# A new order at both ends of an eight-core two-layer kernel: transposes before gate products, the last head's copy on VectorE, the last row stored by tiles

## The chip, the cores and the metric

One Trainium2 chip, all eight of its cores. Each core computes two of the sixteen batch rows on its own; the cores exchange nothing. The metric is the device time in microseconds (us) of the slowest core. On a core, TensorE (PE) does matrix products and transposes into PSUM, VectorE (DVE) and ScalarE (ACT) read PSUM, GpSimd (POOL) works on SBUF alone, and SyncE (SP) issues most of the loads and the stores.

## The reference

Two adaLN layers on x [16, 256, 128], float32. Cut to what matters:

```python
mod = (silu(L0_c) @ L0_wmod).reshape(16, 6, 1, 128)          # sa, ca, ga, sb, cb, gb
h = layernorm(x) * (1 + ca) + sa
x = x + ga * scan_layer(h)       # g = sigmoid(h @ Wg + bg); h_t = (1-g) h_(t-1) + g x_t; @ Wout + bout
h = layernorm(x) * (1 + cb) + sb
x = x + gb * choose_layer(h)     # argmax mask over 8 groups of 64, gathered two-layer MLP
mod = (silu(L1_c) @ L1_wmod)...
h = layernorm(x) * (1 + ca) + sa
x = x + ga * attention(h)        # 16 heads of 64, rotary, causal softmax, output product
h = layernorm(x) * (1 + cb) + sb
x = x + gb * low_rank_gelu(h)    # U1 V1, gelu, U2 V2, bias
```

## The kernel before

The kernel is written engine by engine: each engine has its own program, run in the order in which it is written, and semaphores (`then_inc`, `wait_ge`) tie them together. There is no scheduler. A core holds its 2 rows (row 0 and row 1) as four tiles of 128 tokens, `x[:, tile, :]`; row r has tiles 2r and 2r+1. The four sublayers are called SCAN, CHOOSE, ATTEND and GELU.

**The beginning.** SP issues the loads in the order row 0 of x, SCAN's modulation weights (`wmod`), row 1 of x, mask weights and so on; ACT issues the small ones (`cT`, `wg`, `bg`, then `bout` and `bias`), POOL issues `ident` and `woutT`. PE runs `keep_warm` (L864), matrix products on a constant tile `filler` whose results nobody reads, until the silu of the conditions is there. Then come SCAN's `modulation_products` (L848), its `gate_products` (L857), one filler product, the two transposes `to_d_major` of row 0 (L869), two fillers, and `find_z` (L888), the gate's logits of row 0, which needs `hT` of row 0. Behind `find_z(0)` stand `scan_bias(0)` (L892, waits for `bout`), the product m1 x m2 (L966), and `scan_out(0)` (L898), which waits for VectorE's scan (L401). VectorE normalises row 0 (`xn`, L327), then waits for row 1 of x and takes its statistics (L309), and only then adds the modulation of row 0 (`modT` L357, `hT` L335). Later, in CHOOSE, it computes `gated_input(1)` (`gh`, L396, of row 1's scan) ahead of `modulate(CHOOSE, 0)` (`hT`, L335), for which PE's `find_logits` (L907) waits.

**The middle.** Sixteen units u (eight pairs of heads of each row) of attention: projections L1051, scores L1067, `turn(u)` (transposes L1079 of the exponentials of two heads, and L1084 of the inverse sums), `weigh(u)` L1099, `project_out(u)` L1125. ACT copies the transposed heads from PSUM to SBUF with `turned_to_sbuf` (L776), one copy of 128x512 for each of the two heads, and `weigh(u)` waits for both.

**The end.** In the last unit, `turn(UNITS - 1)` has `project_out(UNITS - 3)` between its transposes of heads and those of the inverse sums. Then `weigh` and `project_out` of the last two units, and GELU: `up` (L1021), gelu on ACT (L831), `down` (L1029). Row 0's `down` is already split around row 1's transposes: two chunks before, two behind. `down` of row 1 accumulates four chunks c into both token tiles j of one PSUM bank. VectorE adds both tiles to x in one instruction (L571), and SP stores the row (L294), 128 KB, and waits for the stores to land (L58).

Of the kernel before, what the change touches and what calls it, by code (L numbers as in the profile page):

```python
# [42 lines left out]
DOWN_Y = (6, 5)  # L43
# [12 lines left out]
def program(nc, a, out):  # L56
    ctx = ExitStack()
    with ctx:  # L58
# [147 lines left out]
        def nth(name, sublayer):  # L206
# [10 lines left out]
            sem(f"attend_{n}") for n in ("qk_ps", "swapped", "turned_cos", "turned_sin", "added_by_dve", "added_by_pool"))  # L217
        oT_ps, oT_out, y_add = (sem(f"attend_{n}") for n in ("oT_ps", "oT", "y_add"))
# [49 lines left out]
        def _(sp):  # L268
# [23 lines left out]
            for r in range(ROWS):  # L292
                sp.wait_ge(each["x"][r], nth("x", GELU))
                sp.dma_start(out[:, r * NT:(r + 1) * NT, :], row_tiles(r)).then_inc(s_out, 16)  # L294
            sp.wait_ge(s_out, 16 * ROWS)
# [9 lines left out]
        def _(dve):  # L305
# [113 lines left out]
            normalise(SCAN, 0)  # L419
            dve.wait_ge(s_x[1], 16)  # L420
            find_stats(SCAN, 1)
            modulations(slice(SCAN, SCAN + 1))
            modulate(SCAN, 0, bank[0][:, 0:T])
# [9 lines left out]
            normalise(CHOOSE, 0)  # L433
            gated_input(1)
            modulate(CHOOSE, 0, bank[4][:, 0:T])
# [100 lines left out]
            for u in range(UNITS - 1):  # L536
# [22 lines left out]
                if u == UNITS - 3:  # L559
                    modulate(GELU, 0, bank[0][:, 0:T])  # L560
            scale_heads(UNITS - 2)
# [16 lines left out]
            for r in range(ROWS):  # L578
                add_gated(GELU, r, bank[DOWN_Y[r]][:, 0:T])
# [118 lines left out]
        def _(act):  # L698
# [110 lines left out]
            for u in range(UNITS):  # L809
# [14 lines left out]
                turned_to_sbuf(u, 1)  # L824
# [10 lines left out]
            for r in range(ROWS):  # L835
                gelus(r)

        @block.tensor
        def _(pe):
# [37 lines left out]
            keep_warm(5, 8)  # L877
            pe.wait_ge(silu_done, 1)
            modulation_products(SCAN)
            gate_products(SCAN, 7, 0)  # L880
            keep_warm(5, 1)
            pe.wait_ge(s_ident, 16)
            to_d_major(SCAN, 0, halves(bank[0]))
            keep_warm(5, 2)
# [81 lines left out]
            pe.matmul(bank[5][:, :], m1T[:, :], m2_bias[:, :], start=True, stop=True).then_inc(m12_ps, 1)  # L966
            pe.wait_ge(s_scan_w, 16)
# [56 lines left out]
            def down(r, chunks=range(FC)):  # L1024
                pe.wait_ge(uv2_gate_in, r + 1)
                for c in chunks:
                    pe.wait_ge(L[GELU]["act"][r], c + 1)
                    for j in range(NT):
                        last = pe.matmul(bank[DOWN_Y[r]][:, j * P:(j + 1) * P], hid[:, r, c, j * P:(j + 1) * P],  # L1029
                                         uv2_gated[:, r, c, :], start=(c == 0 and j == 0), stop=(c == FC - 1),  # L1030
                                         skip_group_check=True)
# [38 lines left out]
            def turn(u):  # L1070
# [9 lines left out]
                if u == UNITS - 1:  # L1080
                    project_out(u - 2)
# [166 lines left out]
```

## Time and profile before

| what | value |
|---|---|
| time, median of 3 runs | 125.18 us (125.13 to 125.64) |
| the profiled execution's own time | 125.64 us |
| its span (core 4, the slowest) | 123.8 us |
| spans of the eight cores | 121.7 to 123.8 us |
| mean granted TensorE clock | 0.999 to 1.000 (rounded, of each core) |
| PE busy | 113.9 us, 92% of the span |
| DVE, ACT, POOL busy | 86.9, 70.3, 63.8 us |
| chain that ended last, by engine | PE 73%, DVE 10%, ACT 5%, DMA 5%, issue 3% |

The time holds 1.8 us more than the span of the slowest core. A row of the timeline gives the start in us from the core's first instruction, the duration, the engine, the line, what is written from what, the number of instructions, and in brackets the idle time ahead of them and what ended it. A float32 product shows as two instructions. Instructions of PE are pipelined: the start of the next one tells more than the end of the last. The eight cores run the same program, but their loads land at different times, so several cores are shown.

### The profile page before, as it was taken

The page shows a single profiled execution, that of the slowest core. Times are in us where ns is not written, and L with a number is a line of the kernel's source. Part 1 is how long each engine was busy: PE and PEld are TensorE (multiplying, and loading weights), DVE is VectorE, ACT ScalarE, POOL GpSimd, SP SyncE. Part 2 cuts the span into 40 slices and gives each one's busy share as a digit, 9 for nine tenths or more (in the row PEclk, how much of TensorE's full clock was granted, in tenths as well). Part 3 has the DMA queues.
Part 4 walks back from the last instruction along what each step waited for, and adds up shares of the span by engine and source line. Part 5 has one row for each costly group of instructions (what it writes and reads, how often), then busy time and mean ns, then how long its engine had stood idle before and what let it go on. Part 6 is the DMA issues. An engine that isn't in the chain of part 4 may idle for free.

```text
span 123.8 us, 2508 instructions; the slowest of 8 cores (121.7 to 123.8 us)
## 1 busy us (share of the span) xinstructions
PE 113.9 (92%) x761; PEld 83.6 (68%) x762; DVE 86.9 (70%) x348; ACT 70.3 (57%) x219; POOL 63.8 (52%) x68
## 2 busy tenths in 40 slices
PE   5998989998999699899999999999999998989891
PEld 1454666764685396676786787687678666678890
DVE  6544878656699969896778669869768796744411
ACT  3224180564135726956955865775695594995350
POOL 4234170352446983788497866498489572000400
DMA  3598999200000000000000000000000000000011
GB/s 77 95 236 151 279 351 330 105 5 0 0 0 0 3 0 5 0 0 5 0 0 5 0 0 0 5 0 3 3 0 0 5 0 0 0 0 8 0 42 42
DMA packets 3741, 5.44 MB, mean 44 GB/s; under 512 B 1134, under 2 KB 2671, under 8 KB 3728
## 3 DMA queue, kind: packets, MB, share of 16 engines
q1 hardware_dynamic: 3086, 5.02, 13.0%
q10 hardware_dynamic: 578, 0.13, 1.7%
q0 software_dynamic: 64, 0.13, 0.5%
q8 instruction: 6, 0.10, 0.3%
q14 instruction: 7, 0.06, 0.1%
HBM read 5.02 MB, written 0.26 MB: 43 GB/s over the span
## 4 chain that ended last, share of the span: by engine, by line
PE 73%; DVE 10%; ACT 5%; DMA 5%; issue 3%; SPq 1%; POOL 1%; DVEq 0%; ACTq 0%
PE bank L1051 10%; PE bank L1099 9%; PE bank L1067 9%; PE bank L1079 7%; PE bank L1037 6%; PE bank L1125 6%; DMA x<-in_x_dram 5%; PE bank L946 3%; PE bank L922 3%; PE bank L1084 3%; PE bank L1029 2%; PE bank L869 2%; PE bank L907 2%; PE bank L917 2%; ACT turned L776 1%
## 5 line engine op out<-in xcount | busy, mean ns | idle before, releaser
L641 POOL TENSOR_TENSOR rope_b<-rope_s,rope_tab 128x512 f32<-128x512 f32 x16 | 20.4, 1273 | 16.5 <-DVE rope_s L460 14.4
L650 POOL TENSOR_TENSOR qk<-rope_a,rope_b 128x512 f32<-128x512 f32 x15 | 19.1, 1276 | 1.2
L588 POOL TENSOR_TENSOR rstd<-var_eps,minus_half 128x2 f32<-128x2 f32 x8 | 5.9, 742 | 25.6 <-DVE var_eps L320 25.5
L776 ACT ACTIVATE turned<-bank 128x512 f32<-128x512 f32 x32 | 17.4, 595 | 2.2 <-PE bank L1084 2.0
L1051 PE MATMUL bank<-hT,w_attn 128*128 128x256 f32 x64 | 16.5, 381 | 0.0
L1067 PE MATMUL bank<-qk 64*128 64x128 f32 (+1 forms) x128 | 14.8, 350 | 1.2 <-ACT val L802 1.2
L785 ACT ACTIVATE probs<-bank,nmax 128x256 f32<-128x256 f32 x32 | 15.4, 481 | 0.0
L481 DVE CUSTOM_DVE_ANT_0 bank<-bank,causal 128x256 f32<-128x256 f32 x32 | 14.9, 466 | 0.0
L1099 PE MATMUL bank<-turned,val 128*64 128x256 f32 (+1 forms) x128 | 13.9, 338 | 0.8 <-ACT turned L776 0.8
L783 ACT ACTIVATE probs<-bank,nmax 128x128 f32<-128x128 f32 x32 | 11.8, 368 | 3.1 <-DVE nmax L481 3.1
L1099 PEld LDWEIGHTS bank<-turned,val 128*64 128x64 f32 x128 | 8.0, 136 | 8.1 <-issue 5.9
L1079 PE MATMUL bank<-ident,probs 128*128 128x128 f32 x96 | 13.1, 273 | 0.0
L1067 PEld LDWEIGHTS bank<-qk 64*128 64x128 f32 x128 | 8.4, 186 | 6.7 <-issue 3.8
L797 ACT ACTIVATE val<-bank 128x256 f32<-128x256 f32 x12 | 4.6, 382 | 14.5 <-PE bank L1037 14.5
L1051 PEld LDWEIGHTS bank<-hT,w_attn 128*128 128x128 f32 x64 | 11.1, 190 | 1.5 <-issue 0.5
L460 DVE STREAM_SHUFFLE rope_s<-bank 128x512 f32<-128x512 f32 x16 | 11.7, 729 | 0.0
L1079 PEld LDWEIGHTS bank<-ident,probs 128*128 128x128 f32 x96 | 11.0, 141 | 0.1
L479 DVE CUSTOM_DVE_ANT_0 bank<-bank,causal 128x128 f32<-128x128 f32 x32 | 9.5, 297 | 2.1 <-PE bank L1067 1.9
L463 DVE TENSOR_TENSOR rope_a<-bank,rope_tab 128x512 f32<-128x512 f32 x16 | 10.8, 674 | 0.0
L1037 PE MATMUL bank<-w_attn,hT 128*128 128x256 f32 (+1 forms) x28 | 10.5, 458 | 0.0
L508 DVE TENSOR_TENSOR oT<-bank,turned 128x256 f32<-128x256 f32 x16 | 6.7, 420 | 2.4 <-PE bank L1099 2.4
L460 DVE LOAD_MASK_SELECT rope_s<-bank x16 | 0.2, 14 | 11.4 <-PE bank L1051 11.2
(119 smaller groups left out, 223.5 us busy)
## 6 DMA issues: line engine op xcount, KB each, us to landing
w_attn<-in_w_attn_dram SPq DMA_DIRECT2D x3, 512.0 KB, 6.8
wmod<-in_wmod_dram SPq DMA_DIRECT2D x4, 192.0 KB, 7.1
w<-in_w_dram SPq DMA_DIRECT2D x2, 256.0 KB, 7.7
rope_tab<-in_rope_dram SPq DMA_DIRECT2D x1, 512.0 KB, 8.0
woT<-in_woT_dram SPq DMA_DIRECT2D x1, 512.0 KB, 9.2
x<-in_x_dram SPq DMA_DIRECT2D x2, 128.0 KB, 4.3
out_dram<-x SPq DMA_DIRECT2D x2, 128.0 KB, 1.7
m_bias<-in_m_bias_dram SPq DMA_DIRECT2D x1, 130.0 KB
```

The lines of the kernel that those rows point to most:

```text
L460: dve.stream_shuffle(rope_s[:, u % 2, :], project_bank(u)[:, :], SWAP).then_inc(swapped, 1)
L481: dve.tensor_tensor_reduce(s[:, P:3 * P], s[:, P:3 * P], causal[:, :], -1.0, FAR, ALU.add, ALU.min, nmax[:, h % 4, 1:2]).then_inc(nmax_don ...
L641: pool.tensor_tensor(rope_b[:, u % 2, :], rope_s[:, u % 2, :], rope_tab[:, 2:4, :].rearrange("p a t -> p (a t)"), ALU.mult)\
L650: pool.tensor_tensor(qk[:, u % QK_DEPTH, :], rope_a[:, u % 2, :], rope_b[:, u % 2, :], ALU.add)\
L776: act.activation(turned[:, h % 4, :], turn_bank(u, side)[:, :], ACT.Copy).then_inc(turned_out, 1)
L783: act.activation(probs[:, h % 4, 0:P], s[:, 0:P], ACT.Exp, bias=nmax[:, h % 4, 0:1], scale=-1.0, accum_out=rsum[:, h % 4, 0:1])
L785: act.activation(probs[:, h % 4, P:3 * P], s[:, P:3 * P], ACT.Exp, bias=nmax[:, h % 4, 1:2], scale=-1.0, accum_out=rsum[:, h % 4, 1:2]).th ...
L1037: return pe.matmul(psum, hT[:, r, tok], w_attn[:, 2, cols], start=True, stop=True)
L1051: last = pe.matmul(project_bank(u)[:, i * T:(i + 1) * T], w_attn[:, i, cols], hT[:, r, :], start=True, stop=True)
L1067: last = pe.matmul(score_bank(h)[:, at], pair[:, queries], pair[:, keys], start=True, stop=True)
L1079: pe.transpose(turn_bank(u, side)[:, cols], probs[:, h % 4, cols], ident[:, :])
L1099: last = pe.matmul(weigh_bank(u)[side, kt * P:T], val[:, t, kt, head * DH:(head + 1) * DH], turned[:, h % 4, 2 * kt * P:(2 + kt) * P], sta ...
```

## The change

At the beginning, on PE: nine fillers in place of eight ahead of the modulation products; row 0's transposes come ahead of the gate products, and one filler (in place of one and two) stands between them and `find_z(0)`; a new filler into bank 1 stands between the product m1 x m2 and `scan_out(0)`. On VectorE: the modulation of row 0 comes ahead of row 1's statistics (and of the wait for row 1's load), and `modulate(CHOOSE, 0)` ahead of `gated_input(1)`.

At the end: the last head is copied by VectorE (behind `invert(UNITS - 1)`, ahead of `scale_heads(UNITS - 2)`), ACT copies one head of the last unit; `weigh(UNITS - 1)` waits for both. `project_out(UNITS - 3)` moves from inside `turn(UNITS - 1)` to behind it. `down` of row 1 writes its tile 0 to bank 5 and its tile 1 to bank 7, signals each, VectorE adds each on its own, SP stores the first (64 KB), ACT the second (64 KB).

```diff
-DOWN_Y = (6, 5)
+DOWN_Y = ((6, 6), (5, 7))
@@ sync
-            for r in range(ROWS):
-                sp.wait_ge(each["x"][r], nth("x", GELU))
-                sp.dma_start(out[:, r * NT:(r + 1) * NT, :], row_tiles(r)).then_inc(s_out, 16)
-            sp.wait_ge(s_out, 16 * ROWS)
+            sp.wait_ge(each["x"][0], nth("x", GELU))
+            sp.dma_start(out[:, 0:NT, :], row_tiles(0)).then_inc(s_out, 16)
+            sp.wait_ge(each["x"][last_row], nth("x", GELU))
+            sp.dma_start(out[:, TILES - NT:TILES - 1, :], x[:, TILES - NT:TILES - 1, :]).then_inc(s_out, 16)
+            sp.wait_ge(s_out, 16 * (ROWS + 1))
@@ vector, beginning
             normalise(SCAN, 0)
+            modulations(slice(SCAN, SCAN + 1))
+            modulate(SCAN, 0, bank[0][:, 0:T])
             dve.wait_ge(s_x[1], 16)
             find_stats(SCAN, 1)
-            modulations(slice(SCAN, SCAN + 1))
-            modulate(SCAN, 0, bank[0][:, 0:T])
@@
-            gated_input(1)
             modulate(CHOOSE, 0, bank[4][:, 0:T])
+            gated_input(1)
@@ vector, end
+            dve.wait_ge(turned_ps, 2 * UNITS)
+            dve.tensor_copy(turned[:, (2 * UNITS - 1) % 4, :], turn_bank(UNITS - 1, 1)[:, :]).then_inc(last_turned, 1)
@@
-            for r in range(ROWS):
-                add_gated(GELU, r, bank[DOWN_Y[r]][:, 0:T])
+            add_gated(GELU, 0, bank[DOWN_Y[0][0]][:, 0:T])
+            dve.wait_ge(each["biased"][last_row], nth("biased", GELU))
+            for j in range(NT):
+                i = last_row * NT + j
+                dve.wait_ge(each["y"][last_row], nth("y", GELU) + j)
+                dve.tensor_tensor(x[:, i, :], x[:, i, :], bank[DOWN_Y[last_row][j]][:, j * P:(j + 1) * P], ALU.add)\
+                   .then_inc(each["x"][last_row], 1)
@@ scalar
-                turned_to_sbuf(u, 1)
+                if u < UNITS - 1:
+                    turned_to_sbuf(u, 1)
@@
+            act.wait_ge(each["x"][last_row], nth("x", GELU) + 1)
+            act.dma_start(out[:, TILES - 1, :], x[:, TILES - 1, :]).then_inc(s_out, 16)
@@ tensor, beginning
-            keep_warm(5, 8)
+            keep_warm(5, 9)
             pe.wait_ge(silu_done, 1)
             modulation_products(SCAN)
+            pe.wait_ge(s_ident, 16)
+            to_d_major(SCAN, 0, halves(bank[0]))
             gate_products(SCAN, 7, 0)
             keep_warm(5, 1)
-            pe.wait_ge(s_ident, 16)
-            to_d_major(SCAN, 0, halves(bank[0]))
-            keep_warm(5, 2)
@@
+            keep_warm(1, 1)
             pe.wait_ge(s_scan_w, 16)
             scan_out(0)
@@ tensor, end: turn, weigh and the order of the last units
-                if u == UNITS - 1:
-                    project_out(u - 2)
@@
-                pe.wait_ge(turned_out, 2 * u + 2)
+                pe.wait_ge(turned_out, 2 * u + (1 if u == UNITS - 1 else 2))
+                if u == UNITS - 1:
+                    pe.wait_ge(last_turned, 1)
@@
             turn(UNITS - 1)
+            project_out(UNITS - 3)
             weigh(UNITS - 2)
```

PE at the beginning, before, from the first fillers to `scan_out(0)`:

```order
L864 MATMUL bank5<-filler 128x512 x8
L848 MATMUL bank6<-silu,wmod 128x2 x2
L857 MATMUL bank7<-wmod,silu 128x128 x2
L864 MATMUL bank5<-filler 128x512
L869 MATMUL bank0<-ident,xn 128x128 x2
L864 MATMUL bank5<-filler 128x512 x2
L888 MATMUL bank2<-hT,wg 128x256
L892 MATMUL bank4<-bout,ones 128x256
L966 MATMUL bank5<-m2_bias,m1T 128x512
L898 MATMUL bank4<-woutT,scanned 128x128 x2
```

And after (L881 is the transposes, L869 now the gate products, L899 `find_z`):

```order
L876 MATMUL bank5<-filler 128x512 x9
L860 MATMUL bank6<-silu,wmod 128x2 x2
L881 MATMUL bank0<-ident,xn 128x128 x2
L869 MATMUL bank7<-wmod,silu 128x128 x2
L876 MATMUL bank5<-filler 128x512
L899 MATMUL bank2<-hT,wg 128x256
L903 MATMUL bank4<-bout,ones 128x256
L977 MATMUL bank5<-m2_bias,m1T 128x512
L876 MATMUL bank1<-filler 128x512
L909 MATMUL bank4<-woutT,scanned 128x128 x2
```

Of the eleven fillers ahead of `find_z(0)` ten are left, the transposes stand one place earlier, and one filler stands ahead of `scan_out(0)`.

VectorE where CHOOSE of row 0 meets the scan of row 1, before:

```order
L357 TENSOR_SCALAR modT<-bank6 128x2 x2
L327 TENSOR_SCALAR xn<-x,mean_var,rstd 128x128 x2
L396 TENSOR_TENSOR gh<-g,hT 128x256
L335 TENSOR_SCALAR hT<-bank4,modT 128x256
L401 SCALAR_TENSOR_TENSOR scanned<-keep,gh 128x256
```

And after:

```order
L359 TENSOR_SCALAR modT<-bank6 128x2 x2
L329 TENSOR_SCALAR xn<-x,mean_var,rstd 128x128 x2
L337 TENSOR_SCALAR hT<-bank4,modT 128x256
L398 TENSOR_TENSOR gh<-g,hT 128x256
L403 SCALAR_TENSOR_TENSOR scanned<-keep,gh 128x256
```

`hT` and `gh` have changed places.

PE in the last units of attention, before (bank 4 and 5 hold unit 14, bank 0 and 3 unit 15):

```order
L1084 MATMUL bank5<-ident,inv_wide 128x128
L1079 MATMUL bank0<-ident,probs 128x128 x3
L1079 MATMUL bank3<-ident,probs 128x128 x3
L1125 MATMUL bank7<-woT_gated,oT 128x128 x2
L1084 MATMUL bank0<-ident,inv_wide 128x128
L1084 MATMUL bank3<-ident,inv_wide 128x128
L1099 MATMUL bank6<-turned,val 64x256 x2
L1099 MATMUL bank6<-turned,val 64x128 x2
L1099 MATMUL bank4<-turned,val 64x256 x2
L1099 MATMUL bank4<-turned,val 64x128 x2
```

And after:

```order
L1094 MATMUL bank5<-ident,inv_wide 128x128
L1091 MATMUL bank0<-ident,probs 128x128 x3
L1091 MATMUL bank3<-ident,probs 128x128 x3
L1094 MATMUL bank0<-ident,inv_wide 128x128
L1094 MATMUL bank3<-ident,inv_wide 128x128
L1137 MATMUL bank7<-woT_gated,oT 128x128 x2
L1111 MATMUL bank6<-turned,val 64x256 x2
L1111 MATMUL bank6<-turned,val 64x128 x2
L1111 MATMUL bank4<-turned,val 64x256 x2
L1111 MATMUL bank4<-turned,val 64x128 x2
```

The output product of unit 13 now stands behind both transposes of the inverse sums.

## Rows read from the trace of the kernel before

**Rows 1.** Spans of three of the eight cores, with the mean granted clock.

```profile
core 3: 122.6 us, clock 1.000
core 4: 123.8 us, clock 1.000
core 6: 123.6 us, clock 0.999
```

**Rows 2.** Timeline of core 4, beginning: start us, us, instruction [idle before <-releaser].

```profile
7.78 0.48 DVE L309 BATCH_NORM_STATS2 stats<-x 128x6 f32<-128x128 f32 x2 [2.02 <-DMA x<-in_x_dram]
...
9.12 1.19 PE L888 MATMUL bank<-hT,wg 128*128 128x256 f32 x2 [0.16 <-DVE hT L335]
```

**Rows 3.** Timeline of core 6, beginning, PE and DVE.

```profile
1.45 3.59 PE L864 MATMUL bank<-filler 128*128 128x512 bf16 x8 [1.45 <-DVE filler L404]
...
5.09 0.98 PE L848 MATMUL bank<-silu,wmod 128*128 128x2 f32 x4
...
5.63 0.60 DVE L327 TENSOR_SCALAR xn<-x,mean_var,rstd 128x128 f32<-128x128 f32 x2 [0.84 <-POOL rstd L588]
5.93 1.20 PE L857 MATMUL bank<-wmod,silu 128*128 128x128 f32 x4
...
6.93 0.63 PE L864 MATMUL bank<-filler 128*128 128x512 bf16 x1
...
7.36 0.63 PE L869 MATMUL bank<-ident,xn 128*128 128x128 f32 x2
...
8.11 0.54 DVE L335 TENSOR_SCALAR hT<-bank,modT 128x256 f32<-128x256 f32 x1 [0.35 <-PE bank L869]
...
8.80 1.19 PE L888 MATMUL bank<-hT,wg 128*128 128x256 f32 x2
...
11.97 0.68 PE L898 MATMUL bank<-woutT,scanned 128*128 128x128 f32 x4 [0.22 <-DVE scanned L401]
```

**Rows 4.** Timeline of core 3, where `bout` landed late.

```profile
9.52 0.67 PE L892 MATMUL bank<-bout,ones 128*128 128x256 f32 x2 [0.45 <-DMA bout<-in_bout_dram]
...
11.06 0.68 PE L898 MATMUL bank<-woutT,scanned 128*128 128x128 f32 x4
```

**Rows 5.** Timeline of core 4, CHOOSE of row 0.

```profile
16.61 0.38 PE L869 MATMUL bank<-ident,xn 128*128 128x128 f32 x2
...
16.92 0.43 DVE L396 TENSOR_TENSOR gh<-g,hT 128x256 f32<-128x256 f32 x1 [0.54 <-ACT g L719]
...
17.26 0.54 DVE L335 TENSOR_SCALAR hT<-bank,modT 128x256 f32<-128x256 f32 x1
...
17.86 1.98 PE L907 MATMUL bank<-m,hT 128*128 128x512 f32 x4 [0.52 <-DVE hT L335]
```

**Rows 6.** Timeline of core 4, the last two units of attention.

```profile
108.91 0.44 DVE L492 STREAM_SHUFFLE inv_wide<-inv 128x256 f32<-128x256 f32 x1
...
109.27 0.61 PE L1125 MATMUL bank<-woT_gated,oT 128*128 128x128 f32 x4
...
109.71 0.38 PE L1084 MATMUL bank<-ident,inv_wide 128*128 128x128 f32 x2
110.02 1.08 ACT L776 ACTIVATE turned<-bank 128x512 f32<-128x512 f32 x2 [0.23 <-PE bank L1084]
...
111.25 0.87 PE L1099 MATMUL bank<-turned,val 128*64 128x256 f32 x8 [0.36 <-ACT turned L776]
```

**Rows 7.** Timeline of core 4, the last product and the last add.

```profile
119.27 1.95 PE L1029 MATMUL bank<-uv_gated,hid 128*128 128x128 f32 x16
121.25 0.42 DVE L571 TENSOR_TENSOR x<-x,bank 128x256 f32<-128x256 f32 x1 [3.17 <-PE bank L1029]
```

**Rows 8.** Issues of DMAs: out<-in engine op xcount, KB each, us to landing.

```profile
out_dram<-x SPq DMA_DIRECT2D x2, 128.0 KB, 1.7
```

**Rows 9.** Stretches of core 4's last us: length, busy times, PEclk, DMA share, GB/s.

```profile
122.50:123.00 0.50, 0.00 (x0) 0.00 (x0) 0.00 (x0) 0.00 (x0) 0.00 (x0) 1.00 0.77 260
```

**Rows 10.** Groups by shape, DVE: the nearest to a 128x512 copy from PSUM.

```profile
L463 DVE TENSOR_TENSOR rope_a<-bank,rope_tab 128x512 f32<-128x512 f32 x16 | 10.8, 674 | 0.0
```

More of the change, by code:

```diff
@@ L217, in program @@
             sem(f"attend_{n}") for n in ("qk_ps", "swapped", "turned_cos", "turned_sin", "added_by_dve", "added_by_pool"))
+        last_turned = sem("attend_last_head_turned")
         oT_ps, oT_out, y_add = (sem(f"attend_{n}") for n in ("oT_ps", "oT", "y_add"))
@@ L433, in _ @@
             normalise(CHOOSE, 0)
+            modulate(CHOOSE, 0, bank[4][:, 0:T])
             gated_input(1)
-            modulate(CHOOSE, 0, bank[4][:, 0:T])
             scan(1)
@@ L1028, in down @@
                     for j in range(NT):
-                        last = pe.matmul(bank[DOWN_Y[r]][:, j * P:(j + 1) * P], hid[:, r, c, j * P:(j + 1) * P],
-                                         uv2_gated[:, r, c, :], start=(c == 0 and j == 0), stop=(c == FC - 1),
-                                         skip_group_check=True)
-                if c == FC - 1:
-                    last.then_inc(each["y"][r], 1)
+                        last = pe.matmul(bank[DOWN_Y[r][j]][:, j * P:(j + 1) * P], hid[:, r, c, j * P:(j + 1) * P],
+                                         uv2_gated[:, r, c, :], start=(c == 0 and (j == 0 or r == last_row)),
+                                         stop=(c == FC - 1), skip_group_check=True)
+                        if c == FC - 1 and (j == NT - 1 or r == last_row):
+                            last.then_inc(each["y"][r], 1)
             def project_v(r, psum, tok, cols):
```

## The prediction

> **What bounds the kernel now.** I read the spans of the cores first, then the chain of waits of two cores, then the timeline at the two places that the diff touches. TensorE is busy for 92% of the span and the chain lies on it for 73%, so a gain must shorten TensorE's own sequence or a wait that stands in it. The slowest cores are 4 and 6; core 3 is 1.2 us behind core 4 [rows 1]. Between the two places that change, TensorE works without longer gaps, so an advance at the beginning should pass through to the end, if no load stands in its way. The loads of the attention are issued long before they are needed, and nothing of their order changes.
>
> At the beginning two different things end the wait for the first gate product `find_z(0)`. On core 4 VectorE sat 2.02 us until row 1 of x had landed, at 7.78, and only then made row 0's `hT`; `find_z` started at 9.12 [rows 2]. This is work for row 0 held up by a load for row 1. On core 6 there was less of that: TensorE itself ran fillers, modulations, gates, filler, transposes, two fillers one after another, and `find_z` started at 8.80, 0.15 behind `hT`, which ended at 8.65 and had waited for the transposes [rows 3].
>
> **The beginning, on core 6.** All starts are from rows 3. Eight fillers from 1.45, each 0.43 apart (the spacing of 6.93 and 7.36), leave TensorE free at 4.88; the modulations started at 5.09. Nine leave it free at 5.30: 0.21 later. From the modulations' start to that of the gates are 0.84, so 6.14 in place of 5.93. The transposes need `xn`, ready at 6.23: they start at about 6.28 in place of 7.36. They occupy one spacing of 0.43, the gates 1.00 (5.93 to 6.93), the filler 0.43: `find_z` can start at 6.28 + 0.43 + 1.00 + 0.43 = 8.14. `hT` is then no longer in the way: the transposes end at 6.91 and `hT` 0.54 and a little after, at about 7.6. Gain: 8.80 - 8.14 = 0.66. The new filler ahead of `scan_out(0)` costs 0.43 at most, at the clock of these rows, and half of it at the full clock; TensorE idled 0.22 there waiting for the scan [rows 3]. I take it as hidden, and 0.2 as what it costs if it is not.
>
> On core 4 the same sum gives a start near 8.1 (its `xn` is earlier than core 6's, its modulations the same), against 9.12 [rows 2]: 1.0. So core 4 gains more than core 6 and the two end close together; core 6, which gains least, decides. VectorE's statistics of row 1 move behind `hT` and still end before `gh` of row 0 is due; POOL's work for row 1 stays where it was, behind its own wait for `bg`; ACT's copies of the gates come about 0.8 later than before and still ahead of the sigmoid of row 0. These I cost at nothing.
>
> **CHOOSE of row 0.** `find_logits` waited 0.52 for `hT`, which started at 17.26; the transposes had ended at 16.99, but `gh` of row 1, released by ACT, went first, at 16.92 [rows 5]. With `hT` first it starts at 17.05: gain 0.21, taken as 0.2. The scan of row 1 behind it starts some 0.3 later; its product has a second and more until it is due, behind 1.98 of logits [rows 5]. What is late next is VectorE's search for the largest logit, by a few hundredths; TensorE has other products meanwhile. Bounds 0 and 0.21.
>
> **The last unit.** `weigh` of unit 15 started at 111.25 after 0.36 of waiting for ACT, which copied its two heads one after another from 110.02 to 111.10 [rows 6]. After the change the inverse sums are transposed without the output product ahead: 0.44 earlier (109.27 to 109.71), but not before the shuffle ends at 109.35. Both copies then start near 109.8, on two engines. VectorE's copy I take as 0.67, that of the multiply of the same shape [rows 10]; ACT's is 0.54. Both are done by 110.5. TensorE has 0.44 of output product and 0.87 of `weigh` of unit 14 to do meanwhile: shuffle end 109.35, inverse sums 0.3, output product 0.44, `weigh` 0.87 give about 110.97 for the next `weigh`, against 111.25: gain 0.28. Bounds: 0.1, if the two copies take twice as long together, and 0.36, the whole wait. `project_out` is moved, not shortened. VectorE is idle where its copy goes; behind it waits only `scale_heads` of unit 14, which needs the `weigh` that is still running then.
>
> The split of row 0's `down` around row 1's transposes, which the change is also named after, is there before as well. It costs and gives nothing.
>
> **The last store.** Sixteen products from 119.27, then one add of 0.42 from 121.25, ready at 121.67 [rows 7]. Tile 0 is now complete two products, 0.2, earlier; its add (0.30, by the two 128x128 operations in 0.60 of rows 3) fits ahead of the second tile's, which starts about 121.27 and ends at 121.57. Gain 0.1. The store took 1.7 from issue to landing for 128 KB [rows 8], and the bytes moved within the half us from 122.5, 260 GB/s of it [rows 9]. Each half has 64 KB; if time goes with bytes half of that is saved, 0.25, if it goes with the number of pieces, which stays, nothing. I take 0.2. Together 0.3, bounds 0.0 (a dearer issue from ACT eats it) and 0.4.
>
> By the Trainium skill (DMA: Bandwidth & Descriptors, "Anatomy of one DMA") a transfer costs a fixed part and bytes over 436 GB/s; halving 128 KB would then save 0.15, an estimate from that page, and the sum below would be 0.05 smaller. The same page ("Issuing engines are not separate DMA queues") says that issuing from a second engine saves only the sequencer's time; no row of the kernel before has two stores in flight.
>
> **The sum.** Core 6: 0.66 + 0.2 + 0.28 + 0.3 = 1.44, span 123.6 to 122.2. Core 4: 1.0 + 0.2 + 0.28 + 0.3 = 1.8, span 123.8 to 122.0. The profiled execution goes from 125.64 to about 124.0. It lies 0.46 above the median of 125.18, with its slowest core one whose row 1 came late; an ordinary execution gains what core 6 does: 125.18 - 1.44 = 123.7. Own range of this case: 123.2 to 124.2.
>
> **Rivals.**
>
> A, a late small load takes the gain of the beginning. On core 3 TensorE waited 0.45 for `bout` after `find_z`, until 9.52, and `scan_out` followed straight behind the next product at 11.06, with no wait for the scan [rows 4]. There an earlier `find_z` gives nothing and the new filler costs its 0.2. Such a core gains 0 to -0.2, then 0.2 + 0.28 + 0.3: 0.6 to 0.8. Core 3 would end near 122.0, hardly below core 6's 122.2. If `bout` is late on the slowest core in most executions, the time is 124.4 to 124.6. For it: the load is issued by ACT behind others. Against it: on core 6 no row shows such a wait.
>
> B, the clock rises earlier on the slow cores. `find_z` took 1.19 on cores 4 and 6 [rows 2, 3], the bias product of the same shape 0.67 on core 3 [rows 4]: 1.2 GHz there, 2.4 GHz here. On both slow cores TensorE had paused between fillers and modulations, 0.2 on core 6 [rows 3]; the ninth filler closes that. If the slow cores reach 2.4 GHz by 7 us, they save another 0.5 and more, and the loads bind next: 122.9.
>
> C, slower. The order now has a hole that the gates used to fill: between the modulations and the transposes TensorE waits for `xn`. It is 0.14 on core 6, and longer where row 0 lands late. If the clock stays at 1.2 GHz for it through the stretch paced by TensorE, the four products of 1.98 [rows 5] and the four of their shape ahead of them cost nearly 2 us each more at worst, some 2.2 for one such set with the products around it: 123.7 + 2.2 = 125.9. It decides from the point where the slowest core is still at 1.2 GHz at about 14 us. Against it: more fillers come before, and a pause of 0.2 did not keep core 6 down beyond 11.97, where the four products took 0.68.
>
> D, the parts do not add up: the advance meets a wait in the middle, or the ends give their lower bounds. Then 0.1 to 0.5 in all, 124.9.
>
> **Chances.** Forecast 0.60, A 0.22, B 0.08, D 0.06, C 0.04. The range 123.0 to 124.6 holds the forecast, nearly all of A and a part of B. A measurement of this kernel tells 0.5%, 0.6 us, from no change; the border is 124.55. Faster: 0.60 + 0.08 and 0.14 of A, 0.82. Same: 0.08 of A and D, 0.14. Slower: 0.04.
>
> **What would show it.** `find_z(0)` starts near 8.1 on cores at the low clock, behind a filler and not behind `hT`; row 1's statistics no longer stand ahead of `hT`. If `bout` has a wait, A. `find_logits` of row 0 waits about 0.3 in place of 0.52. The wait of `weigh` for ACT's copy is gone and the copy on VectorE takes near 0.67. The last add ends 0.1 after the last product sooner than now, and the store lands within 1.5 of its issue. The prediction fails if the landing of loads differs between executions by more than the gain, or if a wait of about a us appears between 30 and 108 us.

## The result and the profile after

The changed kernel took 124.62 us in the median of 8 executions (123.41 to 127.5), the kernel before, on the same chip and between them, 125.43 us (8 executions). The ratio is 0.9875, with a 95% interval of 0.983 to 0.992: faster by 1.6 us, at least by 1.0. Ratios here compare undisturbed executions alone, while the medians of all executions hold the disturbed ones too. Over all executions the gain is 0.8 us here and 0.7 in a second session (124.77 against 125.49), whose ratio was 0.9917 (0.987 to 0.996). Both intervals hold the forecast, 123.7 from 125.18 or 0.988.

The profiled execution took 124.14 us, 1.50 less than that of before. The slowest cores of the two executions differ, and so do the landings of their loads. So all eight cores are read in both, over the same six stretches of TensorE's program, all in us, each the mean of eight cores:

| stretch | before | changed | difference |
|---|---|---|---|
| start to `find_z(0)` | 8.30 | 7.60 | -0.70 |
| `find_z(0)` to `find_logits(0)` | 8.37 | 8.50 | +0.13 |
| `find_logits(0)` to the last unit's transposes of heads | 90.76 | 90.76 | 0.00 |
| those to the first product of `up` | 4.58 | 4.21 | -0.37 |
| `up` to the last `down` of row 1 | 6.08 | 6.08 | 0.00 |
| last `down` of row 1 to the end of the span | 4.58 | 4.40 | -0.18 |
| span | 122.66 | 121.54 | -1.12 |

The middle is the same to 0.01 us: what is gained at the beginning arrives at the end in full. The first stretch of the end has the same length on every core (4.20 or 4.21 against 4.57 or 4.58); the last one is 4.32 to 4.55 against 4.53 to 4.65. The cores differ above all in the beginning, and in these two executions the slowest core is one with a late beginning.

Which of its two levels TensorE's clock had at `find_z` is read from the duration of `find_z` itself: 0.67 or near it at 2.4 GHz, 1.06 to 1.19 at 1.2 GHz. (The granted clock of a stretch shows 1.00 there even on cores whose products ran at half speed.) In both executions six cores were at 2.4 GHz and two at 1.2. Compared like with like, `find_z` starts 0.68 earlier on the six (8.08 to 7.40) and 0.75 earlier on the two (8.96 to 8.21).

Spans of three cores of the changed kernel, with the mean granted clock, for [rows 1]; core 0 is the slowest:

```profile
core 0: 122.3 us, clock 1.000
core 4: 120.8 us, clock 1.000
core 6: 121.5 us, clock 1.000
```

**Beginning, core 0.** Timeline of the changed kernel, PE (start, duration, instruction, idle before it and what ended it), for [rows 2, 3, 5]:

```profile
5.26 0.85 PE L860 MATMUL bank<-silu,wmod 128*128 128x2 f32 x4
6.65 0.69 PE L881 MATMUL bank<-ident,xn 128*128 128x128 f32 x2 [0.53 <-DMA ident<-in_ident_dram]
7.13 1.06 PE L869 MATMUL bank<-wmod,silu 128*128 128x128 f32 x4
7.99 0.63 PE L876 MATMUL bank<-filler 128*128 128x512 bf16 x1
8.41 1.06 PE L899 MATMUL bank<-hT,wg 128*128 128x256 f32 x2
...
16.89 1.12 PE L918 MATMUL bank<-m,hT 128*128 128x512 f32 x2 [0.37 <-DVE hT L337]
```

`find_z` stands behind a filler, as forecast, at 8.41. That is 0.27 later than the 8.14 of the prediction, since the transposes now meet the load of `ident` with 0.53 of waiting, where the most that a core of the kernel before waited for it was 0.16. On core 2, also at 1.2 GHz and with no such wait, `find_z` starts at 8.00. `find_logits` waits 0.37 for `hT` in place of 0.52.

The same view of core 6, where `find_z` and the product m1 x m2 wait for small loads:

```profile
7.61 0.70 PE L899 MATMUL bank<-hT,wg 128*128 128x256 f32 x2 [0.63 <-DMA bg<-in_bg_dram]
8.14 0.59 PE L903 MATMUL bank<-bout,ones 128*128 128x256 f32 x2
9.50 1.12 PE L977 MATMUL bank<-m_bias,m1T 128*128 128x512 f32 x2 [0.76 <-DMA m_bias<-in_m_bias_dram]
```

And of core 1, where a part of `wmod` lands late:

```profile
14.50 0.61 PE L860 MATMUL bank<-silu,wmod 128*128 128x2 f32 x4 [0.55 <-DMA wmod<-in_wmod_dram]
```

Over the eight cores TensorE waits for a load six times between 4 and 18 us, 3.34 us together, or 0.42 per core; before it was three times and 0.77 (0.16 for `ident`, 0.45 for `bout` [rows 4], 0.16 for `wmod`), 0.10 per core. In the second session's profile of the changed kernel it is eight times and 4.42, 0.55 per core, and there `bout` is the one that is late most often. Two of its four waits (cores 1 and 3 of that execution):

```profile
9.74 0.67 PE L903 MATMUL bank<-bout,ones 128*128 128x256 f32 x2 [1.11 <-DMA bout<-in_bout_dram]
8.89 0.67 PE L903 MATMUL bank<-bout,ones 128*128 128x256 f32 x2 [0.90 <-DMA bout<-in_bout_dram]
```

**Beginning, core 4**, which meets no late load on TensorE and is at 2.4 GHz (`find_z` 0.67). DVE, POOL and ACT in the same view:

```profile
6.80 0.38 ACT L723 ACTIVATE gate_raw<-bank 128x256 f32<-128x256 f32 x1 [3.07 <-PE bank L869]
...
7.27 1.09 POOL L602 TENSOR_SCALAR gate_raw<-gate_raw 128x256 f32<-128x256 f32 x1 [0.32 <-ACT gate_raw L723]
...
8.41 0.42 DVE L398 TENSOR_TENSOR gh<-g,hT 128x256 f32<-128x256 f32 x1 [0.55 <-ACT g L728]
8.44 0.66 POOL L605 TENSOR_SCALAR gate_sign<-gate_raw 128x256 f32<-128x256 f32 x1
...
8.94 0.70 DVE L403 TENSOR_TENSOR_SCAN scanned<-keep,gh 128x256 f32<-128x256 f32 x1
...
9.07 1.07 POOL L597 TENSOR_TENSOR rstd<-var_eps,minus_half 128x2 f32<-128x2 f32 x1
...
10.18 0.60 DVE L329 TENSOR_SCALAR xn<-x,mean_var,rstd 128x128 f32<-128x128 f32 x2 [0.23 <-POOL rstd L597]
```

This is a chain that the prediction left out. The gates come later from TensorE, so POOL's `gate_sign` comes later, so row 1's `rstd` behind it, so row 1's `xn`, and row 1's transposes start 3.72 after `find_z` (10.84 - 7.12), where the kernel before had 3.53 to 3.59 on most cores at 2.4 GHz.

**The last unit, core 0**, for [rows 6]:

```profile
108.43 0.44 PE L1094 MATMUL bank<-ident,inv_wide 128*128 128x128 f32 x2
108.71 0.61 PE L1137 MATMUL bank<-woT_gated,oT 128*128 128x128 f32 x4
108.91 0.69 DVE L564 COPY turned<-bank 128x512 f32<-128x512 f32 x1 [0.53 <-PE bank L1094]
109.25 1.52 PE L1111 MATMUL bank<-turned,val 128*64 128x256 f32 x16
```

All sixteen instructions of the two `weigh` run as one piece. The wait of 0.36 is gone, and the copy on VectorE takes 0.69 where the prediction had 0.67.

**The last store, core 0**, for [rows 7]; then the issues with KB and us to landing (the 128 KB are row 0's), for [rows 8], and the stretch with GB/s at its end, for [rows 9]:

```profile
117.93 1.95 PE L1041 MATMUL bank<-uv_gated,hid 128*128 128x128 f32 x16
119.76 0.49 DVE L587 TENSOR_TENSOR x<-x,bank 128x128 f32<-128x128 f32 x2 [3.02 <-PE bank L1041]
120.07 0.34 SPq L296 DMA_DIRECT2D out_dram<-x  x1
120.28 0.36 ACTq L848 DMA_DIRECT2D out_dram<-x  x1
```

```profile
out_dram<-x SPq DMA_DIRECT2D x1, 128.0 KB, 1.7
out_dram<-x SPq DMA_DIRECT2D x1, 64.0 KB, 1.6
out_dram<-x ACTq DMA_DIRECT2D x1, 64.0 KB, 1.6
```

```profile
121.00:121.50 0.50, 0.00 (x0) 0.00 (x0) 0.00 (x0) 0.00 (x0) 0.00 (x0) 1.00 0.81 236
```

The last add ends 2.32 after the last sixteen products begin (120.25 - 117.93), before 2.40 [rows 7]: 0.08. The halves land 1.6 after their issue on this core and 1.6 to 1.8 on the eight, the whole row took 1.7 or 1.8. Most of the last bytes still move within one half us.

### The profile page after: what moved, and what is told of

Read it like the earlier page. It is cut to its first block, busy times and chain, and to the rows that moved or that the text cites. A ratio compares the mean times of both kernels' runs of the same rounds, so it can differ in the third digit from the quotient of the medians.

```text
span 122.3 us, 2509 instructions; the slowest of 8 cores (120.8 to 122.3 us)
## 1 busy us (share of the span) xinstructions
PE 113.3 (93%) x761; PEld 84.0 (69%) x762; DVE 88.0 (72%) x350; ACT 69.9 (57%) x218; POOL 64.3 (53%) x68
## 4 chain that ended last, share of the span: by engine, by line
PE 78%; DVE 8%; DMA 4%; ACT 4%; issue 3%; POOL 1%; DVEq 0%; ACTq 0%; POOLq 0%
PE bank L1063 10%; PE bank L1111 10%; PE bank L1079 9%; PE bank L1091 8%; PE bank L1049 6%; PE bank L1137 6%; DMA ident<-in_ident_dram 4%; PE bank L957 3%; PE bank L1094 3%; PE bank L933 3%; PE bank L881 3%; PE bank L1041 2%; PE bank L869 2%; PE bank L918 2%; PE bank L928 2%
## 5 line engine op out<-in xcount | busy, mean ns | idle before, releaser
L785 ACT ACTIVATE turned<-bank 128x512 f32<-128x512 f32 x31 | 16.8, 595 | 2.0 <-PE bank L1094 1.8
L465 DVE TENSOR_TENSOR rope_a<-bank,rope_tab 128x512 f32<-128x512 f32 x16 | 10.8, 673 | 0.0
```

The costliest lines, as they stand in the source:

```text
L785: act.activation(turned[:, h % 4, :], turn_bank(u, side)[:, :], ACT.Copy).then_inc(turned_out, 1)
```

## The experiments

Twelve runs of eleven kernels, in three sessions. The kernel before ran beside each session (125.39, 125.49 and 125.50 us in the median of all executions). Stretches are means of the eight cores of the profiled execution; "falls" counts, over all executions of a kernel, the cores with a mean granted clock of 0.96 to 0.99, out of all core runs. The kernel before has 22 falls in 720.

| kernel | ratio (95%) | median of all, us | `find_z` | to `find_logits` | transposes to `up` | `down` to end | falls |
|---|---|---|---|---|---|---|---|
| beginning alone | 0.995 (0.991 to 0.999) | 126.46 | 7.65 | 9.04 | 4.58 | 4.57 | 8 / 96 |
| end alone | 0.998 (0.995 to 1.001) | 125.09 | 8.36 | 8.43 | 4.21 | 4.37 | 3 / 96 |
| row 1's statistics first | 0.999 (0.994 to 1.003) | 126.06 | 7.90 | 8.54 | 4.21 | 4.37 | 21 / 96 |
| one last store | 0.993 (0.991 to 0.996) | 124.59 | 7.65 | 8.55 | 4.20 | 4.59 | 5 / 96 |
| changed, both sessions | 0.988, 0.992 | 124.62, 124.77 | 7.60, 7.43 | 8.50, 8.57 | 4.21 | 4.40, 4.42 | 11 / 160 |
| `bg` apart | 0.988 (0.984 to 0.991) | 125.75 | 7.65 | 8.57 | 4.21 | 4.37 | 5 / 96 |
| gates first | 0.996 (0.993 to 0.998) | 124.88 | 7.96 | 8.44 | 4.21 | 4.38 | 12 / 96 |
| gates first, `bg` apart (two sessions) | 0.988, 0.990 | 124.27, 124.72 | 7.62, 7.80 | 8.33, 8.39 | 4.20, 4.21 | 4.40, 4.35 | 4 / 144 |
| VectorE's copy alone | 0.992 (0.989 to 0.995) | 124.39 | 7.55 | 8.48 | 4.29 | 4.41 | 3 / 56 |
| moved product alone | 0.993 (0.989 to 0.997) | 125.86 | 7.68 | 8.44 | 4.33 | 4.36 | 3 / 80 |
| CHOOSE as before | 1.009 (1.006 to 1.013) | 126.48 | 7.48 | 8.87 | 4.21 | 4.37 | 6 / 32 |

The ratios scatter by several tenths of a per cent between kernels whose stretches are alike, since each execution is set by its worst core. The stretch from the transposes to `up` repeats to 0.01 where nothing in it is changed, the last one lies within 4.35 to 4.42 where the end is as changed, so the terms of the end are read from them. Five of the variants have a median of all executions above that of the kernel before, the beginning alone by 1.1 us, though `find_z` starts earlier in each. The last column is a part of the reason, and the rivals below come back to it.

**Beginning alone, end alone.** The whole of the diff's beginning without its end, and the reverse:

```diff
 beginning alone: pe.begin, dve.begin, CHOOSE   as changed
-beginning alone: last head, project_out(13), last row's tiles
+                 as in the kernel before
 end alone: the reverse
```

> The whole new beginning with the end of before. Theory (the parts add, each changes only its own stretch): from the start to find_logits of row 0 the core is 0.7 to 1.0 us earlier, the stretch from the last unit's transposes of heads to the end of the span stays at 15.2 us, and the time is 0.9 us (0.7%) below before. Rival (loads bind the beginning): the start of find_z follows the landing of ident or bg, the cores differ by more than 1 us in it, and the time is only 0 to 0.5 us below before.

> The beginning of before with the whole new end. Theory: the stretch from the last unit's transposes of heads to the end of the span takes 14.7 us in place of 15.2 on every core, whatever the loads did, and the time is 0.6 us (0.45%) below before. Rival (the end is worth nothing, the gain is that of the beginning): 0.1 us or less.

By the ratios the beginning is worth 0.6 us and the end 0.3, against 0.9 and 0.6 expected; the beginning's rival, 0 to 0.5, is nearer. Over all executions, without the cores of the column on falls, the mean span of a core is 122.66 before, 122.14 with the beginning alone and 122.13 with the end alone: 0.52 and 0.53. Their sum is 1.05, near the 1.16 of both together (122.68 to 121.52, over both sessions of the changed kernel). Where no clock falls, the two halves add up. The end's stretch is 14.66 (4.21 + 6.08 + 4.37), as expected. The end alone leaves `find_z` where it was (8.36), the beginning alone leaves the end where it was (4.58 and 4.57).

In the profiled execution of the beginning alone the clock fell on three cores. Core 4, timeline and then stretches (busy times, PEclk third from the right):

```profile
6.64 0.41 PE L869 MATMUL bank<-ident,xn 128*128 128x128 f32 x2 [0.93 <-DVE xn L327]
...
7.86 1.09 PE L887 MATMUL bank<-hT,wg 128*128 128x256 f32 x2
9.73 1.19 PE L891 MATMUL bank<-bout,ones 128*128 128x256 f32 x2 [0.79 <-DMA bout<-in_bout_dram]
10.72 1.91 PE L965 MATMUL bank<-m_bias,m1T 128*128 128x512 f32 x2
...
19.11 1.12 PE L906 MATMUL bank<-m,hT 128*128 128x512 f32 x2 [0.37 <-DVE hT L335]
```

```profile
6.00:8.00 2.00, 1.21 (x8) 0.89 (x9) 1.46 (x7) 0.47 (x2) 0.19 (x1) 0.99 0.89 227
8.00:10.00 2.00, 1.22 (x3) 0.53 (x4) 0.96 (x5) 1.03 (x3) 1.92 (x3) 0.50 1.12 176
10.00:12.00 2.00, 2.00 (x4) 1.03 (x4) 1.58 (x5) 0.00 (x0) 0.90 (x2) 0.50 0.80 219
```

TensorE had 2.4 GHz, waited 0.93 for `xn` until 6.64, and its clock was 1.2 GHz from 8.0 on; the wait of 0.79 for `bout` came only after the fall. The product m1 x m2 then takes 1.91 in place of 1.02, and `find_logits` starts at 19.11, the core's span is 125.1. The fall stands behind the hole that the prediction's rival C names, the wait for `xn` which the gates used to fill. That the hole is its cause is not shown: in the same execution core 1 had no such hole, waited 0.58 for `wmod` until 14.79, and fell to 1.2 GHz near 16.9.

**Row 1's statistics first again, one last store again.**

```diff
 row 1's statistics first (vector)
+            dve.wait_ge(s_x[1], 16)
+            find_stats(SCAN, 1)
             modulations(slice(SCAN, SCAN + 1))
             modulate(SCAN, 0, bank[0][:, 0:T])
-            dve.wait_ge(s_x[1], 16)
-            find_stats(SCAN, 1)
 one last store: down of row 1 into one bank, one add, one store of 128 KB
```

> The changed kernel with one thing undone: VectorE again waits for row 1 of x and takes its statistics ahead of row 0's modulation. Theory: on cores where row 1 lands after 7 us find_z waits for hT and starts 1 us later than in the changed kernel, on the others it starts as there; time 0.3 to 0.8 us above the changed kernel. Rival (only TensorE's order counts): within 0.2 us of the changed kernel on every core.

> The changed kernel with the last row added and stored whole again (one bank, one add, one store of 128 KB by SyncE). Theory: from the last product's start to the end of the span 4.58 us as before in place of 4.37: 0.2 us above the changed kernel. Rival (the prediction's sum, 0.3): 0.3 us. Second rival (a store of half the size from each of two queues saves nothing beside the earlier add): 0.1 us.

With the statistics first `find_z` is 0.3 to 0.5 later in the mean, as the run's theory has it: on four cores it waits for `hT` again and starts at 8.10 to 8.69, on the other four it starts at 7.42 to 7.57 as in the changed kernel. Core 0 of that kernel:

```profile
7.02 0.49 DVE L311 BATCH_NORM_STATS2 stats<-x 128x6 f32<-128x128 f32 x2 [1.26 <-DMA x<-in_x_dram]
...
8.35 0.67 PE L899 MATMUL bank<-hT,wg 128*128 128x256 f32 x2 [0.93 <-DVE hT L337]
```

It is also the kernel with the most falls of the clock, 21 in 96. On the cores where row 1 lands late the earlier transposes bring little: TensorE only waits for `hT` instead. Without the cores that fell, the mean span of a core is 121.81 against the changed kernel's 121.52: 0.3, the lower end of what was expected. One last store costs 4.59 from `down` to the end in place of 4.40: the edit is worth 0.19, as the run's theory has it, and nothing else moved. The time does not show it (124.59 against 124.62 and 124.77). Whether the part of the transfer comes from the halved size or from the second queue was not taken apart.

**`bg` on its own semaphore, gates first, and both.**

```diff
 bg apart
-            act.dma_start(bg[:, :], ...).then_inc(s_wg, 16)
+            act.dma_start(bg[:, :], ...).then_inc(s_bg, 16)
-            pe.wait_ge(s_wg, 32)
+            pe.wait_ge(s_wg, 16)          # ACT's sigmoid and POOL wait for s_bg
 gates first
-            keep_warm(5, 9)
+            keep_warm(5, 8)
             modulation_products(SCAN)
+            gate_products(SCAN, 7, 0)
             pe.wait_ge(s_ident, 16)
             to_d_major(SCAN, 0, halves(bank[0]))
-            gate_products(SCAN, 7, 0)
-            keep_warm(5, 1)
+            keep_warm(5, 2)
```

> The changed kernel again, beside the three variants of its beginning that follow. Both theories: a ratio of 0.988 to 0.991 (mean span of an undisturbed core about 1.0 to 1.2 us below that of the kernel before), and on a few cores of a hundred a fall of the clock behind the first transposes, where TensorE waits for a small load or for xn; such an execution is 0.5 to 2 us longer.

> The changed kernel with the load of bg on a semaphore of its own, so that find_z(0) waits for wg alone. Theory 1 (the advance now meets small loads): on the cores whose find_z waited for bg (0.63 on core 6 of the changed kernel) it starts with no wait, and the mean span of a core falls by 0.1 to 0.3 against the changed kernel. Theory 2 (m_bias and bout bind right behind): find_z is earlier, the products behind it wait as much longer, and the time stays within 0.1.

> The changed kernel with TensorE's beginning in the order of the kernel before (eight fillers, modulations, gates, then the transposes), without the filler between gates and transposes and with two fillers behind them: the gates fill the wait for xn again. Theory 1 (what the new beginning gains is the removal of row 1's statistics from ahead of hT and of one filler): find_z(0) starts at 8.2 to 8.5 on cores at 1.2 GHz and near 7.1 on those at 2.4 GHz, the span is within 0.2 of the changed kernel's, and fewer cores have a fall of the clock. Theory 2 (the transposes ahead of the gates are what gains, as the prediction's sum for core 6 has it): find_z starts 0.3 to 0.5 later than in the changed kernel and the span is 0.3 to 0.5 longer.

> Both edits together: gates ahead of the transposes, and bg on its own semaphore. If each is worth what theory 1 says it is the shortest of the four, 0.1 to 0.4 below the changed kernel; if small loads bind right behind find_z it equals the run with the gates first alone.

> The candidate for a version that beats the changed kernel, in a second session: gates ahead of the transposes with no filler between, bg on its own semaphore. Theory 1: TensorE has no pause between modulations and transposes, fewer cores lose the full clock again than the 11 of 160 of the changed kernel, mean core span 121.3 to 121.5, ratio to the kernel before 0.986 to 0.989. Theory 2 (its better ratio in the first session was the spread between executions): ratio 0.990 to 0.993 and as many falls of the clock.

With `bg` apart no `find_z` waits for `bg`, but the sum to `find_logits` is 16.22 (7.65 + 8.57), against 16.10 and 16.00 for the changed kernel. The wait of core 6 was not worth anything in the mean; theory 2 of that run fits. The changed kernel itself, run again, gave 0.992, just outside the 0.988 to 0.991 expected, and 7 falls in 96.

With the gates first `find_z` comes 0.36 to 0.53 later in the mean of the profiled execution, as theory 2 said, but on two of its cores it waited 0.76 and 1.10 for `bg`, so more than the order is in that. In all profiled executions together, on cores where TensorE had not waited for a load ahead of it and the clock had not fallen, `find_z` starts in the mean as follows:

| order of the beginning | at 1.2 GHz (cores) | at 2.4 GHz (cores) |
|---|---|---|
| before (also in the end alone) | 8.71 (4) | 8.09 (10) |
| gates first (three runs) | 8.18 (4) | 7.61 (16) |
| transposes first (eight runs) | 8.00 (14) | 7.38 (35) |

So two thirds or more of the advance, 0.53 of 0.71 and 0.48 of 0.71, is there with the gates still ahead: it comes from the filler taken out and from VectorE's new order. The transposes ahead of the gates bring the last 0.2. Neither theory had that. And the span is 0.16 longer (121.68 against 121.52, without the cores that fell), not 0.3, since on the cores at 2.4 GHz 0.2 is made good behind `find_z`. There `find_z` to `find_logits` takes 8.05 (cores 2 and 6), against 8.25 in the changed kernel and 8.20 before. POOL's chain is what differs. Core 1 of the kernel with both edits, POOL, `find_z` at 7.12 as on core 4 above:

```profile
6.64 1.09 POOL L603 TENSOR_SCALAR gate_raw<-gate_raw 128x256 f32<-128x256 f32 x1
7.81 0.40 POOL L606 TENSOR_SCALAR gate_sign<-gate_raw 128x256 f32<-128x256 f32 x1
8.18 0.71 POOL L598 TENSOR_TENSOR rstd<-var_eps,minus_half 128x2 f32<-128x2 f32 x1
```

`rstd` of row 1 ends at 8.89 in place of 10.14, row 1's transposes start 3.59 after `find_z` in place of 3.72, and `find_logits` at 15.23 in place of 15.38. Of the 1.25 by which `rstd` ends earlier, 0.63 is POOL's earlier start on the gates (6.64 in place of 7.27), the rest its shorter operations.

My theory that fewer cores would lose the clock did not hold for the gates first alone (12 in 96, 11 in 160 for the changed kernel). With both edits it was 4 in 144, in 4 of 18 executions, where the changed kernel has 11 in 160, in 10 of 20; that is few to build on. The median over all executions is 124.39 for this version and 124.72 for the changed kernel, over both sessions of each; the ratios, 0.988 and 0.990 against 0.988 and 0.992, are level. In its second session it met theory 1 in the falls (3 in 96) and theory 2 in the ratio (0.990). It may be the better of the two, but no version is shown to beat the changed kernel.

**The two edits of the last unit apart.**

```diff
 VectorE's copy alone (turn)
+                if u == UNITS - 1:
+                    project_out(u - 2)
                 pe.wait_ge(inv_done, u + 1)
 moved product alone (scalar)
-                if u < UNITS - 1:
-                    turned_to_sbuf(u, 1)
+                turned_to_sbuf(u, 1)
```

> The changed kernel with project_out(13) back ahead of the transposes of the last inverse sums: only the copy of the last head on VectorE is left of the two edits of the last unit. From the last transposes of probabilities to the first product of up are 4.58 us in the kernel before and 4.21 in the changed one on every core. Theory 1 (the wait of weigh for the two copies is the whole price, and one edit is enough to remove it): with two engines both copies end near 0.7 after the shuffle's products, before TensorE is free; the stretch is 4.21 to 4.28. Theory 2 (each edit brings a part, as the prediction's sum has it, which used both): 4.35 to 4.45.

> The changed kernel with the last head copied by ACT again: only the moved project_out is left of the two edits of the last unit. ACT's two copies take 1.1 us one after another and start about 0.44 earlier than in the kernel before. Theory 1 (one edit is enough): the stretch from the last transposes to up is 4.21 to 4.30. Theory 2 (both are needed): 4.35 to 4.58.

The stretch is 4.29 with the copy alone, 4.33 with the moved product alone, 4.21 with both, 4.58 with neither. Alone they bring 0.29 and 0.25, together 0.37. Theory 1 is nearer in both runs and missed by 0.01 and 0.03: one edit brings most of the gain and the second the last 0.1, since both shorten the same wait. `weigh` with the copy alone, then with the moved product alone (core 0 of each):

```profile
107.88 1.82 PE L1113 MATMUL bank<-turned,val 128*64 128x256 f32 x16
```

```profile
108.15 1.65 PE L1105 MATMUL bank<-turned,val 128*64 128x256 f32 x16
```

Both hold pauses too short to be listed, beside 1.52 for the sixteen without any.

**CHOOSE as before.**

```diff
-            modulate(CHOOSE, 0, bank[4][:, 0:T])
             gated_input(1)
+            modulate(CHOOSE, 0, bank[4][:, 0:T])
```

> The changed kernel with gh of row 1 ahead of hT of CHOOSE again on VectorE. Theory 1 (the prediction's 0.2): find_logits of row 0 waits 0.5 to 0.6 in place of 0.37, and from find_z(0) to find_logits(0) are 0.15 to 0.2 more than in the changed kernel (8.25 on its undisturbed cores). Theory 2 (in the changed kernel row 1's statistics come later, row 1's xn with them, so gh of row 1 is no longer in the way, or is later itself): under 0.05.

On cores where nothing else waits, `find_z` to `find_logits` takes 8.42 to 8.44 in place of 8.25 or 8.26, and 8.64 in place of 8.47 or 8.48 on the one at 1.2 GHz: 0.17. There `find_logits` waits 0.53 for `hT` in place of 0.37. Theory 1 stands, in the stretch. The ratio of 1.009 is not the price of this edit. It rests on four executions, and in each of them at least one core lost the clock. Core 3 of the profiled one, timeline, then stretches:

```profile
14.67 0.61 PE L860 MATMUL bank<-silu,wmod 128*128 128x2 f32 x4 [0.80 <-DMA wmod<-in_wmod_dram]
...
16.78 0.61 PE L860 MATMUL bank<-silu,wmod 128*128 128x2 f32 x4 [1.05 <-DMA wmod<-in_wmod_dram]
17.25 3.20 PE L918 MATMUL bank<-m,hT 128*128 128x512 f32 x4
```

```profile
16.00:18.00 2.00, 1.22 (x6) 0.98 (x7) 1.22 (x4) 0.37 (x2) 0.00 (x0) 0.96 0.94 319
18.00:20.00 2.00, 2.00 (x3) 0.69 (x3) 1.19 (x2) 0.00 (x0) 0.00 (x0) 0.50 1.00 307
```

Two waits for `wmod`, 1.85 together, then 1.2 GHz from 17.8 on, and the four products take 3.20 in place of 1.98. Whether the old order of CHOOSE makes such falls more frequent stays open.

## Why the prediction came out as it did

The time was right: 123.7 forecast, 0.9875 of 125.18 is 123.6, and by the second session 124.1. For the profiled execution 124.0 was said and 124.14 measured. That the first session came so near is in part luck: the stretches add up to 1.1, not 1.44, and over all executions the kernel took 124.62, where the range ends at 124.6. The terms are less even than the total. They are taken in the order of the prediction.

**`find_z`, 0.66 on cores at 1.2 GHz.** Measured: 8.80 (core 6 before) to 8.41 and 8.00 (cores 0 and 2 after), 0.39 and 0.80, and 0.70 in the mean of all cores. (The second session's mean is 0.87 earlier, but all eight of its cores were at 2.4 GHz, so a part of that is the clock.) The size is right. What the sum missed on the slowest core is the load of `ident`, 0.53 of waiting. The source is less what the change is named after than it seems: with the gates still first, 0.53 of 0.71 is there already. The sum for core 6 holds this without saying so, as it counts ten fillers of 0.43 ahead of `find_z` in place of eleven.

**POOL and ACT at nothing: this step failed.** The prediction said that POOL's work for row 1 stays where it was, behind its wait for `bg`. It stands behind ACT's copy of the gates, and on cores at 2.4 GHz that is now what row 1's `xn` waits for: `find_z` to `find_logits` is 8.25 where 8.20 less the 0.17 of CHOOSE would be 8.03, and 8.05 with the gates first. So 0.2 goes back there. On cores at 1.2 GHz TensorE is late enough to hide it (8.48 against 8.74, 0.26, where CHOOSE alone gives 0.17).

POOL's two operations also took 0.66 and 1.07 on core 4, beside VectorE's `gh` and scan, and 0.40 and 0.71 where they ran ahead of these. By the Trainium skill (SBUF — State Buffer, "SBUF: two separate sides") a VectorE operation with two SBUF inputs and a GpSimd operation that reads SBUF share one pair of ports as a lock, so that the later waits. The trace agrees that the later operation is longer, but not to the figure: held until `gh` ended at 8.83 and then taking its 0.40, `gate_sign` would end at 9.23, and it ended at 9.10. No run here took the overlap alone away.

**The new filler, hidden.** Right: `find_z` to `scan_out` is 3.07 on core 0 (8.41 to 11.48), before 3.17 on core 6 (8.80 to 11.97); on core 4 `scan_out` still waited 0.28 for the scan.

**CHOOSE, 0.2.** Measured 0.17, by the run that undoes it. The wait of 0.37 that is left lies near the 0.3 that was said.

**The last unit, 0.28.** Measured 0.37, just above the upper bound. If the eight instructions of unit 14 take half of the 1.52, the second `weigh` starts 1.6 after the shuffle's end, before 1.90: 0.3, as summed. The last 0.07 lie between that `weigh` and `up`, and no row shows their cause. The two single runs show that either edit does most of it.

**The last store, 0.3.** Measured 0.18 and 0.19. This term was sized too high. The part of the add was 0.08 against 0.1. The part of the transfer was 0.1 against 0.2: 1.6 for each half, 1.7 for the whole. The estimate from the Trainium skill (DMA: Bandwidth & Descriptors, "Anatomy of one DMA"), 0.15, was nearer than mine. The page's fit is of DMAs issued from GpSimd and has about 2.0 us as the fixed part; these two stores, issued by SyncE and ScalarE, landed after 1.6 in all.

**The sum.** 1.44 was said for core 6's kind. In the means it is 0.57 up to `find_logits`, 0.37 and 0.18: 1.12, and 1.16 over all executions. The two edits of the end came to 0.55 where 0.58 was said; the beginning with CHOOSE to 0.57 (0.67 in the second session) where 0.86 was said. The first session's ratio, 1.6, and the 1.5 of its profiled execution lie above what the terms give; the slowest core scatters by that much between executions, and no run shows another source.

**The rivals.** A came true in part, and more broadly than put: not `bout` alone but `ident`, `bg`, `m_bias` and `wmod` too now end waits of TensorE. They take 0.32 to 0.45 per core more than before (0.42 and 0.55 less 0.10), which, with POOL's chain on the cores at 2.4 GHz, is enough for the missing part of the beginning; no run took all these waits away. It is not the whole gain, as A had it. B is not seen: on cores 0 and 2 of the changed kernel the clock rose at 10.2 and 10.3, before on core 6 at 10.8. C was put too low. The kernel before has 22 falls in 720, in 19 of 90 executions; the changed one 11 in 160, in 10 of 20, and in each of these ten the core that fell is the slowest. Their median is 126.1, that of the other ten 124.3; before, the 71 executions without a fall or other throttling have 125.4. So the gain of an execution is 1.1 where no core falls, and the change buys it with more executions in which one does. C was given 0.04; as a risk of every second execution it is what holds the median of all executions at 0.8 below before. Its mechanism, though, is not borne out. Over all runs, executions with a fall are 22 of 102 with the old beginning, 34 of 77 with the new one, 9 of 12 with the new one but row 1's statistics first, and 13 of 30 with the gates first, which fill the hole again. So an earlier beginning goes with more falls, hole or not, and why is open. D, the parts that do not add up, is not seen: the halves measured apart do, to 0.1.

## What to carry to other kernels

When a step on the bound engine is moved ahead, follow every engine that reads what it overtakes, not only the wait that is removed: here the gates' readers on ACT and POOL paid 0.2 of the 0.7 won, on the cores at 2.4 GHz. When several things are moved at once, run them apart before naming the one that pays: here one filler fewer and VectorE's order brought more than the transposes. An advance at the start of a kernel ends at the landing of its loads, and each core meets a different one, so eight cores together gain less than one whose loads came in time. Cut the kernel into stretches between fixed products and compare these on all cores; those that nothing touches repeat here to 0.01 or 0.02 us where the time of the slowest core scatters by 0.5. And count the executions in which the clock falls: they can cost what the edit wins.

## What had not been expected of the hardware

A core that had reached 2.4 GHz fell back to 1.2 GHz after TensorE had waited 0.93 for `xn`; another, of another kernel, after 0.80 and 1.05 for two parts of `wmod`. The fall costs about as much again as the waits. On the first core `find_z` to `find_logits` takes 11.25, where cores 5 and 7 of the same execution take 8.25: 2.2 more beside the 0.79 for `bout`. On the second the stretch behind `find_logits` takes 92.43 in place of 90.76, 1.7 more.

Two stores of 64 KB in flight from two engines landed 1.6 to 1.8 us after issue each, one of 128 KB took 1.7 or 1.8: halving the bytes saved about 0.1.
